# Static step orders of a two-layer fused network laid anew, with zero-operand TensorE steps placed differently

### Which function is being tuned?

```python
x = layernorm(x + L0_attn(x))   # 16 heads; two causal softmaxes (dot-product and "geometric" line logits), mixed by a gate
x = layernorm(x + L0_ffn(x))    # silu(gate) * up, FP4 block quantization of inputs, weights and hidden (width 352)
x = layernorm(x + L1_attn(x))   # mamba block: rms norm, conv of 4, hc = a * hc + b over 256 steps, 256 channels x 16 states
x = layernorm(x + L1_ffn(x))    # gelu MLP (width 512) with low-rank terms made of tokens 1 to 16
```

### Which lines change?

The five strings are replaced; nothing else in the kernel changes. Every engine has the same steps as before, in the same order within each stage, and only their interleaving differs. On TensorE the number of w steps goes from 203 to 191. Counted from one o (mamba's exit) to the next, they were 31, 21, 21, 21, 21, 21, 21, 30 and, after the last o, 16; they are now 66, 6, 5, 5, 8, 14, 22, 50 and, after the last o, 15.

```diff
--- before.py
+++ after.py
@@ -38,43 +38,43 @@
 
 ORDER = {
     "sp": """
-        pppppppcccppccpppcccrrprcrcrrrrppprppplpcclcrrrrrccrrrrppplpccrrrrpccrcrrlrrpppplpcpppccrrrrrrcc
-        rrrpppllcccpprrrrrccrrrpprppllcccrrrcrcpprrprprrppllcccrrrrcrcrrrrllrrrlrrrrrrll
+        ppppppcccppccppppcccrrrrccrrrppprrppplcccrrrrlccrrrrppprpppplcccrrrrcpcrrrrrppppllcprpcrrrrcccrr
+        rrpppllpcpppccrrrcrrpcrrrrpppllpccclrrrrrccrrrrppppllcccrrrrrccrrrrllrrrrrrrrrll
     """,
     "pool": """
-        xppppcppppccnppffpmpcuuuuuuuuuuuuuuuucnoplpplffpmcuuuuuuuuuuuuuuuucnolppplffpuuuuuuuuuuuuucmuucu
-        nolppffppmuuuuuuuuuuuuuuuucclnolppffpplmuuuuuuuuuuuuuuuccunolpplffpcpmuuuuuuuuuuuuuuuunolcffcuuu
-        uuuuuuuuuuuumunollfflmuuuuuuuuuuuuuuuuoll
+        xppppcpppcpcnppffppcmuuuuuuuuuuuuuuucunopplpffclpmuuuuuuuuuuuuuuuucnolppplffcmuuuuuuuuuuuupuuuun
+        oclppffpmpluuuuuuuuuuuuuuuucncolppffppuuuuuuuuuuuuuuluccumnolppffplpuuuuuuuuuuuuuuucucmnollffuuu
+        uuuuuuuuuuucuumnolfflmuuuuuuuuuuuuuuuuoll
     """,
     "act": """
-        ppppppppppppxpppcxpxppccccccccccccccccccccccccccnpppffppppfcmpmmmpmmscccscccccscccscccssccccscss
-        ccssscccsccsssncpppppfflpplpfmmpmmmmssccccccscccssscccccsscccsccsccsscccscssccspnppppplffplpfmmp
-        mmmmsscccccscccsccssccccscccssscccsscccccssccssnpppppflflppfpmmmpmmmssscccccsscscccsscccccssccss
-        ccccccsscccssccnppppplfflppfpmmmpmmmssccccccscccsscccsccccssccsccscsccscccsssspncpppffplpplfpmmm
-        mpmmssccccccccssccccssscccssccsccsccccssscccssnlffclfmmmmmmsscccccscsccscccscccccsscccsssscccscc
-        csscnsffllfmmmmmmssssssssssssssssll
+        pppppppppppcppppxpxxppcccccccccccccccccccccccccccnpppffppppfpmmmpmmmccccssccccsscccsccccsscccsss
+        cccscsccccssssncppppfpflpplpfmmmmpmmsscccccsccccscccssccccccsscscsccccsssccsssnppppcplffpplpfmmm
+        mmmssccccccsscccsscccsscccpssccccccssccccsscssnppppflfplppcfpmmpmmmmsscccscccccsssccscccsssccccc
+        csccsscccsccssppnpppplffplcfmpmmpmmmssccccscccssccsccccccsscscsccccscscccssccssnpppfpflpplpfpmmm
+        pmmmscccsccccsccssccsccccssccsscscccscssccccssnlfflfcmmmmmmsscccccscccsscccscccccssscccsssccccss
+        cccssnffllfmmmmmmssssssssssssssssll
     """,
     "dve": """
-        ppxxpxxxpccccccccccccccccccccccccccxxNxnnccnfffffccccpfffffccpccfccfcmcccccccmcccccmcmssssssssss
-        sssssssNsssnssnssnsfffoffoccocccccplcplfffffcclccfcfcmcclccccmcccccmmcssssssssssssssssssssNssnss
-        snonfffofxcofcccclcplpfffffcclccfccfcmclcccccmccccccmmcsssssssssssssssssNsssnssnssnsfffoffoocccl
-        clfffffpcplcfccfcmcccccccmcccmccmccccscsssssssssssssssssssNssnssslnocconfoffffcclcccclpffffflpcc
-        fccfcmccccccmccccmccmcsssssssssssssssssNsssnssnssnsfffoffocclcoccflcclpffffpcclfccfcmlcccccccmcc
-        ccccmmcssssssssssssssNssssssssnsssnonfoccfofffccllccfffffcclccfccfmcccccccmccccmccmcssssssssssss
-        sssssssNsnsssnsnsfffoffoolfllffffffmllmmmsssssssssssssssssssssssssooollll
+        ppxxxxxxppcccccccccxcccxccccccccccccccNnnccnfffffccccpfffffcccpcfccfcccmcccccmcccccmcmssssssssss
+        ssssNssssssnssnsssnfffoffoccocccccplcplffffflccccxfcfcmccccclmccccccmmcsssssssssssssssssNsssnsss
+        ssnnoffofffoccccclpclpfffffcclccfccfmcccccccmcccccmmccssssssssssssNssssssssnssnsssnfffoffcolcocl
+        cclfffffpplfccfccmcccccccmccccccmcccmcsssssssssssssssssssNssnssssnccoonfolffffcclcccclpffffflpcc
+        fccfmcccccccmccccccmmcsssssssssssssssssNsssnssnsssnffofffolccccocflcclffffpccplfccfcmcccclcccmcc
+        ccccmmcsssssssssssssssssssNsssnsssnonfoccofcfffclcclfffffcclccfccfmcccclcccmccccccmmcsssssssssss
+        sssssssNssnssnssnsffofffooflflfffffmllmmmsssssssssssssssssssssssssooollll
     """,
     "pe": """
-        ppppwwpppwppwwpxpppxccccccccccccxccccccwwcwpccccccccccccccccccccccccccccccccccccccNwcwwnncpnpccc
-        wwwwpffccpffwwwwccppfwccfwwccpwccmccmccmmccmccmmcccwwccccccccccccccccccscwccwcccccscccsscNccscww
-        wwnsnpnsppsspopccffcpccwclclccflfwclpwwlwwwlfccfcwccwwwwwwmccmmcmccmccmmccwccwwcccccwccccccwwscc
-        cccccccscccNccccssccccsscnpswnpnsspoccppplfccfclcclfflwwwwwwpclwwlwfwccfwwccccwmccmcmmccmccmmccc
-        ccwwcccccccccwccccwwccscccccsccscccscNccccccspnsnnpswpwwsspopfccwflpwclcflflcwwwwwwcllffccwwwcwp
-        wcwmccmmccmccmccmcwwmccwwwwccccccccccccsccccccsccccsccwccccsccccNccccscspnsnsnspccopppccplwflccf
-        cclfflccwwwwlwwwwlwfwfccwwwwpccwwwmccmcmmccmccmwccmwccccccccccccccccccsccccsccccccscccNcccscnsps
-        npnpswscspcowfpfcccffcllwwcwlpcwlwwwwlwcwflfccwwwcpwwwcmccmmccmccmccmwccmccccccccccccwwccccccccc
-        ssccwcscccNcccccscsccsnsnnssocclcwwcflflccfflwwwwwllccfwccfcwcwcwwwwmccmmccmccmccmwccmwccwwwwccc
-        ccwccccccccsccccccccccccsccsscNcccccsnnnssssowfffflllllwwflfwwwwwwwwwwwmmmmwmmwmwwwwwwwwsswsswws
-        swwwsssowwlwwwlllllwwwwwwwwwww
+        wwwwwwwwwppwppppwwwwwwwwwpwpwwpppwwwwwwxwwppwwxwccwwcccccwccccpcwccccwcwccxwccccccwcccccccccwccc
+        wccccccwwccccNcccccccccccwnwpnwnwccccwppfwfccwffwwcwwwppwcpfcccfcwwwwwwcccpmccmmcmccmccmmccccccw
+        ccwcccccccccccccccccsccccssccNcccccsnspsnnppsspspocfcpfccclccfclflcclpwllfccfccwcmccmmwcmcmccmmc
+        ccwccwwcccccccccccccccscccccccccsccccNccssccsnsnnspspsccopppflcccflclpcffclpllfccfcccccmwmccmmcc
+        mcmccwmccwcwccwccccccccccsccccscccNcccsccccccscccccsnnnssssppcpopcfpflcclcflfllplffccccpcmccmmcc
+        mccmccmmccccwccwwccccccccccccccswwccccsccscccccNccccccsccscsnppnsnccssopppplcclfccfcclffclwllcff
+        ccwpcccwwmmccmmccmccmmccccccwwcccccccccccswccccccccscccscccwccNcccscsnsnnppcsssppocffcccfflplcwc
+        pllwwccwwlflfcwccwpwwcmccmccmmccmccmmccwccccwwcccccccccccccscccwcscccccccssNccccccscsnsnnsswowcc
+        clwcwwwcflflcfflccwwwwwlwwlfccfccwcccwwmmccmmccmccmmccccwcccwwwcccccwwccccccsccwcccccsccccNcsccc
+        cccscnsnnssssowwffwfflwlwwwwllwwwwwlffwwwwwwlmmmmwmwwmmwwwwwwsswwwwwwwwswwwwwwwswwswswwswswsowww
+        wwwwwlwwlllwwlwwwl
     """,
 }
 
```

### What does the profiler show before the change?

How to read it: one execution, slowest core, us unless ns; L and a number is a source line. 1 busy time by engine, 2 the same in 40 slices (tenths; PEclk the granted TensorE clock), 3 DMA queues, 4 the chain that set the end, 5 groups by cost and what they waited for, 6 DMA issues and landing times.

```text
span 794.7 us, 12170 instructions
## 1 busy us (share of the span) xinstructions
PE 689.8 (87%) x4422; PEld 415.3 (52%) x4422; DVE 612.7 (77%) x1083; ACT 410.1 (52%) x832; POOL 387.3 (49%) x475
## 2 busy tenths in 40 slices
PE   5558968999999899998999899999897999869677
PEld 2225536556654665555546565466454665446224
DVE  1268177999879897998798778998799579973692
ACT  1213533964478447834685348735682439533542
POOL 6532123774368534933495337834573017612571
PEclk6677999999999999999999899999899699988899
DMA  5331300560144103411443004510452005000410
GB/s 138 67 120 50 115 13 9 163 195 25 29 136 143 59 33 117 153 68 61 128 134 136 1 22 137 192 41 2 126 174 90 0 11 181 34 8 1 153 66 8
DMA packets 41241, 66.40 MB, mean 84 GB/s; under 512 B 8041, under 2 KB 30398, under 8 KB 38846
## 3 DMA queue, kind: packets, MB, share of 16 engines
q1 hardware_dynamic: 39006, 64.58, 25.2%
q10 hardware_dynamic: 2176, 1.05, 0.5%
HBM read 57.68 MB, written 7.86 MB: 82 GB/s over the span
## 4 chain that ended last, share of the span: by engine, by line
PE 46%; DVE 30%; issue 12%; ACT 6%; POOL 4%; DMA 1%; SPq 1%; DVEq 0%; ACTq 0%; POOLq 0%
PE ps_s L1005 11%; PE ps_f L1005 11%; PE ps_y L1005 10%; DVE shared L963 10%; PE ps_n L1005 7%; PE ps_v L1005 4%; DVE mx L865 4%; POOL shared L586 3%; ACT probs L670 2%; PE ps_f L1009 1%; DVE bn L783 1%; ACT ps_f L733 1%; DVE x L794 1%; DVE rec L888 1%; DVE shared L972 1%
## 5 line engine op out<-in xcount | busy, mean ns | idle before, releaser
L586 POOL TENSOR_TENSOR shared<-u,bcrow 128x512 f32<-128x512 f32 x128 | 200.1, 1593 | 64.1 <-DMA bcrow<-bc_dram 52.0
L963 DVE TENSOR_TENSOR_SCAN shared<-ps_f,shared 128x512 f32<-128x512 f32 x128 | 151.0, 1207 | 12.0 <-ACT ps_f L733 6.5
L865 DVE TENSOR_REDUCE mx<-ps_s 128x2 f32<-128x512 f32 (+1 forms) x192 | 125.7, 685 | 40.5 <-PE ps_s L1005 38.9
L1005 PE MATMUL ps_s<-stack_mem 72*128 72x128 bf16 (+3 forms) x1024 | 142.7, 257 | 6.9 <-DVE mx L865 5.5
L1005 PE MATMUL ps_y<-shared,ident 128*128 128x512 f32 (+1 forms) x288 | 124.9, 564 | 11.3 <-DVE shared L972 10.5
L733 ACT ACTIVATE ps_f<-delta,amat 128x255 f32<-128x255 f32 x256 | 109.8, 473 | 32.5 <-DVE shared L963 31.7
L1005 PEld LDWEIGHTS ps_s<-stack_mem 74*128 74x128 bf16 (+1 forms) x1024 | 83.3, 102 | 62.5 <-issue 17.6
L1005 PE MATMUL ps_y<-zero_bf 128*128 128x512 bf16 x419 | 112.8, 398 | 1.1 <-DVE zero_bf L806 1.1
L670 ACT ACTIVATE probs<-ps_s 128x512 f32<-128x512 f32 x192 | 103.5, 594 | 19.2 <-PE ps_s L1005 18.8
L972 DVE TENSOR_TENSOR shared<-shared,bcrow 128x1024 f32<-128x1024 f32 x56 | 82.3, 1470 | 1.6
L1005 PEld LDWEIGHTS ps_y<-shared,ident 128*128 128x128 f32 x288 | 51.3, 194 | 52.5 <-issue 32.4
(11 more groups left out here) (213 smaller groups left out, 1061.2 us busy)
## 6 DMA issues: line engine op xcount, KB each, us to landing
bcrow<-bc_dram SPq DMA_DIRECT2D x64, 512.0 KB, 4.2
stack_mem<-stack_dram SPq DMA_DIRECT2D x96, 192.0 KB
stack_dram<-parts SPq DMA_DIRECT2D x24, 256.0 KB, 4.1
x_tm<-in_L_attn_x_dram ACTq DMA_DIRECT2D x8, 128.0 KB, 2.8
xb<-in_L_attn_x_dram SPq DMA_DIRECT2D x8, 128.0 KB, 2.2
out_dram<-y_out SPq DMA_DIRECT2D x8, 128.0 KB, 2.1
fmem<-in_L_attn_conv_w_dram SPq DMA_DIRECT2D x1, 512.0 KB
lmem<-in_L_ffn_W_dram SPq DMA_DIRECT2D x2, 256.0 KB
```

Source lines behind the costliest of these rows:

```text
L586: G.tensor_tensor(bx[:, j % 2, c], u[:, c].unsqueeze(1).to_broadcast([P, 2, T]), bcrow[:, j % RING, 0], ALU.mult).then_inc(bx_sb, 1)
L865: V.tensor_reduce(mx[:, a, min(i, 1), hd[0]:hd[-1] + 1:2], ps_s[:, n % 2].rearrange("p (h n) -> p h n", h=len(hd)), AX.X, ALU.max).then_in ...
L963: V.tensor_tensor_scan(hs[:, j % HB, c].rearrange("p n t -> p (n t)"), ps_f[:, c, :], bx[:, j % 2, c].rearrange("p n t -> p (n t)"), 0.0, ...
L1005: return nc.tensor.matmul(o, lhsT, rhs, start=start, stop=stop, **kw)
```

### What were the times without the change?

| what | before |
|---|---|
| three runs | 797.03, 803.4, 807.55 us; median 803.4 us |
| profiled execution | 796.39 us, span 794.7 us |
| mean granted TensorE clock | 0.931 of full speed |
| busy | PE 689.8 us (87%), DVE 612.7 (77%), ACT 410.1 (52%), POOL 387.3 (49%) |
| chain that ended last | PE 46%, DVE 30%, issue 12%, ACT 6%, POOL 4% |
| matmuls ps_y<-zero_bf | 419 |

### What was expected?

In the dense middle TensorE, a little ahead of VectorE, was taken to set the pace. Sum: 803.4 - 8 (thinner middle) - 5 (front) - 3 (late drops) + 3 (middle's clock) = 790 us, range 770 to 813 us.

### Faster or slower?

Run time went up by 0.69%.

| | before | after |
|---|---|---|
| median of 20 executions | 795.66 us (784.43 to 807.55) | 798.75 us (791.1 to 809.5) |
| ratio | | 1.0069, 95% interval 1.0042 to 1.0096 |
| mean granted clock, median over executions (44 of before, 20 of after) | 0.931 | 0.958 |
| time at the half level, 2 x (1 - clock) x span | 110 us | 67 us |

The kernel became 0.7% slower. The three runs that I had of before (803.4 us) lay above its usual time, so 790 us was also aimed from too high a start. The profiled execution of after is one of the longer of its kind (span 807.8 us, 94 us at the half level where 67 is usual); where its trace is set beside that of before, this has to be kept in mind.

What follows compares the result with a forecast made beforehand.

Steps and rivals of the forecast that it cites:

- the front's clock, minus 5 us: First 100 us: 35 added w steps, mostly in TensorE idle time, keep its clock high; 5 us faster.
- thinner middle frees 8 us: Five middle periods: fewer w steps free 33 us of TensorE time in all, a quarter passed on, 8 us faster.
- orders of the other engines neutral: Whole kernel: the shifted orders of the other engines were counted as neutral.
- The clock lost in the middle, plus 3 us: Middle: it loses its filler and some clock drops to 0.5 are likely; 3 us slower.
- The late drops, minus 3 us: Clock drops at 610 to 630 us: 22 and 50 w in the last two periods; 3 us faster.
- The way to the other side: Middle periods: clock falls to 1.2 GHz some 10 us each, 25 us less 8 relief, about 822 us; slower by over 2%: 0.14.

### Why was the prediction wrong?

**The outcome.** I forecast 790 us from 803.4 us, 1.7% faster. Over 20 executions each the kernel went from 795.66 to 798.75 us, ratio 1.0069 (1.0042 to 1.0096). The clock rose: the time at 1.2 GHz fell from 110 to 67 us per execution. The kernel got nothing for it.

**Main cause.** Two things ate the gain. First, the zero matmuls that raise the clock in the setup stretch (the first 62 us) stand in front of real work and cost more than the clock returns; this is shown by two runs and their traces. Half-level time there fell from 41 to 21 us in the traces. But TensorE's queue runs in its written order: 18 zero matmuls, 7.0 us, now precede the first transposes of x, which start at 18.4 us and not at 11.5 us. The projections behind them are on the path and gain only 2.8 us by the full clock (13.6 us where they take 16.4 us at 1.2 GHz). The loads of the first attention step are issued 3.0 us later, and that step starts at 54.2 us where, with the setup fillers taken out, it starts at 49.0 us. With the 33 setup filler steps taken out, the changed kernel spends 24 us more at the half level and is no slower: 796.6 us, ratio 1.004 (1.0003 to 1.0077). With these steps alone put into the kernel before, that one became 1.0% slower (1.0054 to 1.0144). By the medians, setup filler explains some 2 us of the loss in the new order; as the two intervals overlap, that size is an estimate, while "no gain from setup filler" is shown in both orders.

Second, the new order of the real steps is slower in the middle, which used up what the end gained. From the end of the first recurrence to that of the fourth the changed kernel without its setup filler took 261.8 us in its trace, and the kernel before 249.1 us; from there to the end of the eighth it took 325.8 us and the kernel before 341.5 us. With the same fillers in both orders that first stretch is longer in the new order each time: 271.5 against 249.1 us with the old fillers, 268.0 against 258.4 us with the new ones, 270.7 against 252.2 us with the new front and 21 fillers in each middle period. These are single executions, each pair about 10 us or more apart. With no filler at all the two are close (267.0 against 264.3 us).

**The step that failed: the front's clock, minus 5 us.** I read a granted clock of 0.50 over 10 to 20 us and 50 to 60 us as time to be won, and put the added 35 steps mostly into idle time. In the first of these stretches the half clock does cost time, about 3 us, but the filler that removes it stands on the path itself for 7.0 us. In the old order, the whole new front took the half-level time of the first 100 us from 48 us down to 7 us, and the kernel became 1.0% slower (1.0043 to 1.0164). So the term came out as about plus 8 us in the old order and plus 2 in the new one, not minus 5. A row of before that could have warned me is the wait of the first core step, 4.44 us for the loads of the operand stack: what TensorE gains after the work that those loads carry only makes that wait longer.

```profile
48.78 0.61 PE L1005 MATMUL ps_s<-causal,ident_bf 128*128 128x512 bf16 x1 [4.44 <-DMA stack_mem<-stack_dram]
```

**The step "thinner middle frees 8 us": failed as well.** Less filler did leave TensorE less to do between the first recurrence's end and the fourth's (10.0 us of zero matmuls where there were 32.4 us), but the stretch got 12.7 us longer. The term holds only against the same order with more filler: bringing the middle of the changed kernel back to 21 fillers a period costs about 11 us (ratio 1.0203 against 1.0069). In the old order the new, thinner middle together with the new end costs 2 to 4% on top of the new front (from 801.3 us to between 815.6 and 831.2 us), with half-level time going from 85 to 139 us. I treated relief as a property of the count of fillers. It depends on which waits they fill.

**The step "orders of the other engines neutral": right in the sum, wrong in its parts.** With no filler in either, the new order takes 825.3 us and the old one 822.3 us, with overlapping intervals: about 0.4%, not told from zero. But with fillers the new order is 10 to 22 us slower from the first recurrence to the fourth. And filler and order cannot be judged apart: old fillers in the new order gave 826.2 us, new fillers in the old order 827.4 us, each about as slow as its order with no filler at all.

**The clock lost in the middle, plus 3 us.** Between 100 and 600 us half-level time went from 24 to 55 us in the changed kernel's trace (span 807.8 us); at 0.37 us a piece that is 11 us, an estimate. In the trace without its setup filler (span 794.5 us) it is 31 us, and that makes the term 3 us as forecast. Taking the setup's share, as the traces have it, off the medians leaves 69 us before and 46 us after for everything behind setup, so by the medians the better end outweighs the middle.

**The late drops, minus 3 us: right direction, too small.** Half-level time behind 600 us falls from 38 to 21 us in the traces. From the fourth recurrence's end to the eighth's the changed kernel took 329.9 us, and without its setup filler 325.8 us, where the kernel before took 341.5 us, so 12 to 16 us were gained. Neither the new fillers in the old order (343.6 us) nor the old fillers in the new order (341.8 us) had it; no run gives the end alone to the kernel before.

**The way to the other side.** I had priced the loss of clock in the middle periods at 822 us; its own terms (803.4 + 25 - 8) give 820. Between 100 and 600 us some 31 us of half-level time were added in the one trace and 7 in the other, not 10 us in each period.

**What stays open.** Which engine's new order makes the stretch from the first recurrence to the fourth longer was not isolated: all five strings were exchanged together. Part of it may be filler that stands ahead of ready work as it does in setup: in both kernels filler takes the same TensorE time in all (112.8 us and 111.5 us busy). Filler placed anew for the new order's middle was not tried.

### What carries over to other kernels?

Before buying clock for an engine, follow the path through that stretch. Where the path runs through loads and other engines, as between 28 and 49 us here, half clock cost nothing. Where it runs through the engine itself, set the length of the filler against what the clock gives back: here 7.0 us ahead of the first transposes for 2.8 us. The mean granted clock is no measure of success: it rose from 0.931 to 0.958 while the time rose by 0.7%. When an order is changed, time its stretches one by one: here, with the setup filler out, a middle 13 us longer and an end 16 us shorter hid in a total that hardly moved. Fillers belong to one order of the real steps; whenever that is changed, they have to be placed and timed anew with it.

### What did the runs show of the hardware?

The time of the kernel before varied with its granted clock over 44 executions, with a median of 797 us: 0.37 us of time for each us at 1.2 GHz, correlation 0.92. That is less than the 0.5 us which TensorE's own work loses, as it would be with TensorE on part of the chain only (46% of it by the profile).

A small shift in the front may move the clock far behind it. With the 33 setup fillers put into the kernel before, the same steps stood behind setup, 2.5 us later (first maxima at 65.7 and not 63.2 us). Half-level time behind the first 62 us went from about 69 to 89 us by the medians less the setup's share in one trace each, and by the estimate of 0.37 that is 7 of the 8 us lost. That the shift did it is not shown.

At full clock the projections of setup took 13.6 us where they took 16.4 us at 1.2 GHz: without filler TensorE is busy for 10.1 us of the 16.4, and the rest of the path does not go faster by its clock.
